# When the last three reads of expert results are issued

### What is the reference?

```python
x = x + _L0_attn_ref(_layernorm(x), Wq, Wk, Wv)
y = _layernorm(x)
shared = (silu(y @ wg_s) * (y @ wu_s)) @ wd_s * 0.1
affinity = sigmoid(einsum('bsh,eh->bse', y, centroids))
_, top_idx = top_k(affinity + gate_bias, 2)          # two of 16 experts
# weights: the two affinities over their sum; mask: weights placed by expert
for e in range(16):
    routed += mask[..., e:e+1] * (silu(y @ wg[e]) * (y @ wu[e])) @ wd[e]
x = x + shared + routed
```

### What was edited?

The reads of chunks 5 and 6 stand ahead of the waits for the scatters of all 47 tiles, behind the wait for the last gate-up product. The read of chunk 7 stands behind the waits for ring places 0 to 3. The waits for places 4 to 7 stand behind the last read.

```diff
             sp.wait_ge(pe_gu, ROUTED)
-            for k in range(RING):
+            for n in range(AHEAD, CHUNKS - 1):
+                sp.dma_start(both[n], both_v[n]).then_inc(ld_both[n], 16)
+            for k in range(RING // 2):
                 sp.wait_ge(sc_y[k], 16 * len(range(k, ROUTED, RING)))
-            for n in range(AHEAD, CHUNKS):
-                sp.dma_start(both[n], both_v[n]).then_inc(ld_both[n], 16)
+            sp.dma_start(both[CHUNKS - 1], both_v[CHUNKS - 1]).then_inc(ld_both[CHUNKS - 1], 16)
+            for k in range(RING // 2, RING):
+                sp.wait_ge(sc_y[k], 16 * len(range(k, ROUTED, RING)))
             sp.wait_ge(stored, 16 * CHUNKS)
```

### Where does the old version spend its time?

The page is one execution under the profiler, slowest core; times in us unless marked ns, Lnnn a source line. Parts: engine busy times, 40 slices in busy tenths (PEclk is TensorE's granted clock), DMA queues, the critical chain, the costliest instruction groups (busy, mean ns, idle before and its releaser), DMA issues.

```text
span 229.1 us, 5042 instructions
## 1 busy us (share of the span) xinstructions
PE 200.9 (88%) x1370; PEld 171.3 (75%) x1370; DVE 154.6 (67%) x588; ACT 143.5 (63%) x356; POOL 130.4 (57%) x156
## 2 busy tenths in 40 slices
PE   6767789977978999899898939999999999998973
PEld 2555677875767878777467838999989999997751
DVE  2736658363998589866959942866576666665982
ACT  2445695679578665653995210688878888887310
POOL 4749979237935722672377750077757677777300
PEclk9997999999999999999999997999999999999999
DMA  6984556413992710149032226466756645439595
GB/s 212 345 225 139 158 157 173 137 56 84 256 315 88 287 48 3 69 101 378 9 109 76 94 95 171 105 171 182 206 156 191 185 136 157 138 93 390 169 317 178
DMA packets 32042, 37.55 MB, mean 164 GB/s; under 512 B 3964, under 2 KB 28432, under 8 KB 31504
## 3 DMA queue, kind: packets, MB, share of 16 engines
q1 hardware_dynamic: 25760, 24.61, 37.5%
q0 software_dynamic: 3792, 8.43, 10.1%
q10 hardware_dynamic: 2464, 4.19, 5.3%
HBM read 22.49 MB, written 16.70 MB: 171 GB/s over the span
## 4 chain that ended last, share of the span: by engine, by line
PE 40%; DVE 23%; issue 10%; DMA 9%; ACT 8%; SPq 4%; POOL 4%; POOLq 0%; DVEq 0%; ACTq 0%
PE bank L291 11%; PE bank L293 10%; PE bank L292 10%; DMA expert_out<-y_sb,dest 3%; PE bank L1369 3%; POOL expert_out L528 3%; DMA behind_tiles<-expert_out 3%; DVE pT L790 3%; DMA w_raw<-in_L_ffn_wd_s_dram 3%; ACT w_hi L539 2%; PE bank L1393 2%; SPq L337 2%; ACT xn L553 2%; DVE qT L790 1%; DVE nbias L942 1%
## 5 line engine op out<-in xcount | busy, mean ns | idle before, releaser
L528 POOL DMA_INDIRECT expert_out<-y_sb,dest x47 | 46.7, 994 | 32.6 <-issue 18.4
L790 DVE TENSOR_TENSOR gT_lo<-bank,gT_hi 128x256 fp32r<-128x256 f32 x47 | 19.9, 424 | 19.2 <-ACT gT_hi L713 19.1
L291 PE MATMUL bank<-w_hi,gT_lo 128*128 x94 | 30.2, 321 | 0.0
L490 POOL DMA_INDIRECT expert_rows<-rows,slot_u x24 | 24.1, 1002 | 9.3 <-issue 7.5
L293 PE MATMUL bank<-w_hi,gT_hi 128*128 x94 | 26.4, 281 | 0.0
L292 PE MATMUL bank<-w_lo,gT_hi 128*128 x94 | 26.3, 280 | 0.0
L713 ACT ACTIVATE gT_hi<-bank 128x256 fp32r<-128x256 f32 x47 | 17.6, 377 | 11.0 <-PE bank L1369 11.0
L727 ACT ACTIVATE y_sb<-bank,gate 128x256 f32<-128x256 f32 x47 | 22.3, 474 | 1.9 <-PE bank L293 0.5
L470 POOL TENSOR_TENSOR w_lo<-w_raw,w_hi 128x768 fp32r<-128x768 f32 x10 | 18.2, 1835 | 6.5 <-ACT w_hi L539 6.5
L717 ACT ACTIVATE sg<-bank 128x128 f32<-128x128 f32 x47 | 13.0, 277 | 9.2 <-PE bank L293 9.2
L470 POOL TENSOR_TENSOR w_lo<-rows,w_hi 128x768 fp32r<-128x768 f32 x8 | 14.7, 1840 | 7.0 <-ACT w_hi L539 7.0
(11 more groups left out here) (239 smaller groups left out, 683.5 us busy)
## 6 DMA issues: line engine op xcount, KB each, us to landing
ring<-expert_rows SPq DMA_DIRECT2D x47, 129.0 KB, 2.3
expert_rows<-padding SPq DMA_DIRECT2D x1, 2064.0 KB, 10.1
res<-in_L_attn_x_dram SPq DMA_DIRECT2D x4, 512.0 KB, 6.9
x2T_kept<-x2T SPq DMA_DIRECT2D x2, 1024.0 KB, 7.9
out_dram<-res ACTq DMA_DIRECT2D x8, 256.0 KB, 2.5
behind_tiles<-expert_out SPq DMA_DIRECT2D x3, 512.0 KB, 5.2
rows<-in_L_ffn_wg_dram SPq DMA_DIRECT2D x8, 128.0 KB, 2.2
rows<-in_L_ffn_wu_dram SPq DMA_DIRECT2D x8, 128.0 KB, 2.5
```

Of the source, the lines that this page charges most:

```text
L291: pe.matmul(acc, lo, rhi, start=first, stop=False)
L490: g.indirect_dma_start(expert_rows, bass.IndirectOffsetOnAxis(slot_u[:, b // (B - 1), c, t:t + 1], 0), rows_of[b][:, c, t, :], None).then_ ...
L528: g.indirect_dma_start(expert_out, bass.IndirectOffsetOnAxis(dest[:, k:k + 1], 0), y_sb[:, k, :], None, bounds_check=RESULTS - 1, oob_is_e ...
L790: return v.tensor_tensor(dst, src, hi.bitcast(F32), ALU.subtract)
```

### How fast was the old version?

| | us |
|---|---|
| median of 3 runs | 229.94 |
| lowest and highest run | 227.29, 233.6 |
| profiled execution, its own time | 230.88 |
| its span in the profile | 229.1 |
| TensorE busy | 200.9 (88%) |
| VectorE busy | 154.6 (67%) |
| ScalarE busy | 143.5 (63%) |
| GpSimd busy | 130.4 (57%) |

### What did the forecast say?

The prediction took the end to be bound by the last scatter, the three read issues, chunk 7's read and TensorE's sum of it, afterwards by TensorE's down product: 229.94 - 1.5 = 228.4 us, range 226.4 to 230.2.

### Faster or slower?

Run time went down by 0.9%.

| | before | after |
|---|---|---|
| median, us | 229.5 (20 runs) | 227.55 (20 runs) |
| lowest, us | 227.29 | 225.18 |
| profiled execution, its own time, us | 230.88 | 227.77 |
| its span, us | 229.1 | 226.0 |
| TensorE busy, us | 200.9 | 199.9 |

The ratio is 0.991, with a 95% interval of 0.9884 to 0.9937: 1.4 to 2.7 us faster.

What follows compares the result with a forecast made beforehand.

Steps and rivals of the forecast that it cites:

- How much reaches the end: At the kernel's end, the final add and its store move up by 1.5 us, from 229.94 to 228.4 us.
- TensorE's down product as the new limit: In the tail, the shared expert's down product, untouched by the change, lets chunk 7's sum start at about 222.2.
- VectorE ready sooner: In the tail, VectorE loses waits of 0.63 and 1.44 us, 2.07 in all, and does not become the limit.
- when chunk 7 goes out: On SyncE, the scatter started at 209.45 lands within 4 us; chunk 7's read goes out near 213.5, 3.7 us earlier.
- The way to the other side: Early reads delay chunks 0 to 3 by 4.9 us; the tail loses 4.5, gains 1.5: 232.9 us; no separate chance.

### Why was the prediction right?

**The main cause.** In the kernel before, the reads of chunks 5, 6 and 7 went out together after the last scatter had landed, and two engines waited for them at the end: TensorE 1.51 us for chunk 7 and VectorE 0.63 us for chunk 5 (in a second trace 0.50 us, for chunk 6). The change ends both waits. From TensorE's first product of the last down step to VectorE's last add, the kernel took 7.37 us before and 5.63 after. With every read left where it was, and only the three sums fed with data that had long landed, the same stretch took 5.64 us and the kernel 0.989 (0.9851 to 0.9929) of its time before: the waits are the whole of it.

**How much reaches the end.** The prediction gave 1.5 us, the idle time that the row of TensorE's last sum shows, and 228.4 us; measured were 1.74 us in the stretch and 1.95 us between the medians (229.5 and 227.55). Of the 0.85 us by which the kernel came out below 228.4, 0.44 lie in the start: the forecast went from 229.94, the median of three runs, where twenty gave 229.5. The term was a little too small, for two reasons that the rows show. The 1.51 us are counted from the modelled end of the product ahead, but products follow each other 0.12 us apart; from start to start, the gap before was 223.76 - 221.97 = 1.79 us and after it is 220.66 - 220.54 = 0.12, so 1.67 us were to be had. And the four matmuls of the sum took 1.96 us after the wait and 1.88 without one. The Trainium skill, "Trainium Kernel Development and Optimization", Performance Expectations, calls matmul busy time a bad metric for how close a kernel is to roofline, because matmuls are pipelined. The trace agrees that they are: spans of 0.28 us start 0.12 us apart.

**What bounds the end afterwards.** The prediction had TensorE's down product as the new limit and VectorE ready sooner. So it is: no engine waits for chunks 5 to 7, TensorE's sum follows the down product at once, and VectorE still has 0.42 us to spare ahead of its last add. That margin is thin. With only TensorE's wait for chunk 7 taken away, VectorE's wait of 0.65 us for chunk 5 held the stretch at 5.99 us.

**The step that missed: when chunk 7 goes out.** The prediction let the scatter that frees chunk 7's place land within 4 us and so issued the read 3.7 us earlier. It landed 5.4 us after its start (at 207.99; the read was issued at 213.50), and counted from the last tile's silu the read went out 2.2 us earlier (6.1 us behind it, 8.3 before). No row stood behind the 4 us; the one scatter whose landing was known, the last of the kernel before, took 2.41 us from 213.77, and the last of the reads of chunks 0 to 4 landed at 214.2. The scatter in question falls into these reads, when the busy share of the 16 DMA engines was 1.01 before (206 to 212 us) and 0.99 in the matching stretch after. The two early reads are the smaller part of the delay: in a second trace of the unchanged kernel the same scatter landed in 4.6 us, over the 4 us as well, and with chunk 7 alone issued early its read followed 5.2 us behind the scatter's start, against 5.5 in the changed kernel. The Trainium skill, "DMA: Bandwidth & Descriptors", Issuing engines are not separate DMA queues, says that transfers started by ScalarE, SyncE or GpSimd run on the same 16 DMA engines and interleave. The traces agree: GpSimd's scatters land more slowly while SyncE's reads run (4.6 to 5.4 us against 2.41).

**It cost nothing, for chunk 7's early issue is not what pays.** With chunks 5 and 6 early and chunk 7 left behind all scatters, the stretch took 5.68 us: chunk 7, with no other read ahead of it, landed in 4.0 us, 0.2 us before it was wanted, where behind two other reads it had taken 6.43. Early issue of chunk 7 only widens that margin to 2.2 us (issued at 213.50, 5.0 us to land, wanted at 220.66). Done by itself it lengthens the stretch: the last scatter then lands in 4.16 us in place of 2.41, chunks 5 and 6 go out later still, VectorE waits 2.85 us for chunk 5, and the stretch grew to 8.19 us. The whole time, at 0.9979 (0.9932 to 1.0026), cannot tell that from no change.

**The way to the other side**, which the prediction priced at 232.9 us, was that the early reads hold up the reads of chunks 0 to 3. The queues did fill: the busy share of the DMA engines in the four microseconds from 3.1 us behind the last tile's silu went from 0.50 to 1.02. The windows of the kernel before and then those of the changed one, set 1.47 us earlier to match (columns: stretch, us, busy time and instructions of PE, PEld, which is TensorE's weight load, DVE, ACT and POOL, clock, DMA share, GB/s):

```profile
206.00:212.00 6.00, 5.18 (x39) 4.64 (x38) 3.51 (x13) 4.26 (x13) 4.58 (x5) 1.00 1.01 387
212.00:216.00 4.00, 4.00 (x19) 3.33 (x18) 3.90 (x8) 1.01 (x2) 2.18 (x3) 1.00 0.50 159
216.00:224.00 8.00, 5.96 (x33) 4.32 (x33) 6.75 (x11) 1.44 (x3) 0.00 (x0) 1.00 0.92 296
```

```profile
204.53:210.53 6.00, 5.17 (x39) 4.64 (x38) 3.50 (x13) 4.27 (x14) 4.58 (x5) 1.00 0.99 373
210.53:214.53 4.00, 4.00 (x19) 3.31 (x18) 3.90 (x8) 0.99 (x2) 2.19 (x3) 1.00 1.02 384
214.53:222.53 8.00, 7.48 (x37) 4.72 (x35) 7.05 (x11) 1.47 (x3) 0.00 (x0) 1.00 0.71 224
```

But the reads ahead had been issued first and landed first: VectorE's add of chunk 3 stands 5.7 us behind the last tile's silu in both traces (214.58 - 208.86 and 213.12 - 207.39), and the read of chunk 4, the last of the five, landed 5.3 us behind it before and 4.7 after. The early reads fill a stretch in which the DMA engines had been half idle.

### What carries over to other kernels?

When several transfers feed the end of a kernel, look at which engine waits for which of them; moving the ones that nobody waits for longest can still pay, because the last one then has no read ahead of it (4.0 us against 6.43 here), while hastening only the last one can push the wait onto another engine. A landing time is a price for the queue it was measured in (a scatter: 2.41 us with most reads landed, 4.6 to 5.4 us amid them). And a gain below 1% is better read from a stretch between two instructions, which repeated to 0.04 us here, than from whole times, where a kernel against itself came out at 0.997.

### What did the runs show of the hardware?

A read of 512 KB with no other read ahead of it landed in 3.5 to 4.0 us, the third of three issued together in 6.43, and the last of five in 8.5. The scatter of one tile landed in 2.41 us at the end of the kernel before, in 4.16 beside one read of 512 KB, in 4.6 while the reads of chunks 0 to 4 were landing, and in 5.4 with two more reads issued behind those. The idle time printed for a matmul behind a pipelined one was 1.51 us where the gap between starts had grown by 1.67 us.
